# A decoder of twelve sub-layers on one core: the write of a normalised tile moved behind the next residual, and keys prepared first

## The chip, the cores and the metric

The kernel runs on one core of a Trainium2 chip, as one program. The metric is device time in microseconds (us). The kernel before took 2907.35 us, the median of three runs (2907.16, 2907.35, 2910.64). The engines are named as in the profile: PE is TensorE (PEld its weight loads), DVE is VectorE, ACT is ScalarE, POOL is GpSimd, SP is the queue of SyncE that issues DMAs.

## The reference, cut to what matters

Twelve sub-layers follow one another, each as `x = layernorm(x + f(x))` over x of 32 sequences, 64 positions, 256 channels, all in float32. The change touches sub-layer 2 (layer 2 below), which the code names `l1_...`, and sub-layer 5 (layer 5), which it names `l4_...` (the code counts from 0). Both are attention with 16 heads of width 16 and a causal mask:

```python
# sub-layer 2 (l1): queries x, keys and values from the context, 4 kv heads
q, k = rms_norm(x) * q_w, rms_norm(ctx) * k_w        # then rope on both
attn = softmax(causal(q @ k.T / 4)); y = attn @ v @ w_out.T

# sub-layer 5 (l4): a latent context of 64 channels, expanded to keys and values
qp = x @ Wq.T
k, v = split(ctx @ Wkv_expand.T, 2)
attn = softmax(causal(qp @ k.T / 4)); y = attn @ v @ Wout.T

x = (x + y - mean) / sqrt(var + 1e-5)                # after each
```

Sub-layer 6 (`l5`) uses a weight matrix turned into -1, 0, 1 by a threshold; that is computed on DVE while sub-layer 5 runs (`l5_ternary`).

## The kernel before

x stays on chip as 16 tiles (NT) of 128 positions, that is two sequences each; four tiles are a group. A layer is one instruction stream per engine, each written out as a Python loop over t in a fixed order. Engines meet only at semaphores: `L.after("name", n)` is the state in which n pieces called name are done. There is no planner; the order in which the loops call their parts is the order on each engine. A layer starts when every tile of the one before is written (`x_written`).

A tile passes through these steps, all `core_...` functions: scores on PE (L3519, and L3526 adds the mask), maximum over keys and its subtraction on DVE (L3605, L3612), exp on ACT (L3578), transposes of the weights on PE (L3534) and their copy on ACT (L3585), products with the values on PE (L3554), division on DVE (L3619, L3623), transposes of the result on PE (L3563) and copy on ACT (L3592), output projection on PE (L3570). Then comes the residual on DVE (L3631), statistics and aggregates (L3636, L3643), 1/sqrt(variance) in two small POOL instructions (L3654, L3656), and the write of the normalised tile by DVE (L3648). The products with the values of tile t wait until the residual of tile t - 1 has been read out of PSUM (`r_kept`).

In pass t the engines work on several tiles at once. PE does scores of t + 2, values of t, transposes of t + 1, result and output of t. DVE does the residual of t - 1, max of t + 2, division of t, shift of t + 2, statistics of t - 1, and, last, the write of t - 1. Residual sums and statistics have two buffers each.

In sub-layer 2 (`l1_dve`, L872) DVE also prepares the keys of a group, `keys(g)` (L885 to L902), in every fourth pass, and POOL does the rope of the queries (L940 to L949). In sub-layer 5, eight fills per group, two in each pass, stand between the steps of a tile: `l4_fill` on PE and `l4_take` on ACT. They use two PSUM banks in turn; fill n waits until fill n - 2 has been taken. Of a group's fills, k = 0, 1 turn x (two tiles each), 2, 3 make the queries, 4, 5 the keys, 6, 7 the values. Taking a fill of keys is four ACT instructions, one for each mask of `hmask_q` (L3713). `quad_fills` (L3673) starts with fills 0 to 9 at t = -2, the first eight before the first scores; those of group g are done in passes 4g - 6 to 4g - 3. The eighth fill also releases a DMA that swaps halves of the values (`l4_sync`). On ACT, the takes of a pass come ahead of the exp of tile t + 2. At t = 6 DVE computes the ternary weights, behind its write.

Of the kernel before, what the change touches and what calls it, by code (L numbers as in the profile page):

```python
# [17 lines left out]
ACT = mybir.ActivationFunctionType  # L18
# [4 lines left out]
P = 128  # L23
NT = TOK // P
# [847 lines left out]
def l1_dve(dve, m, L):  # L872
    w = m.w
    dve.wait_ge(m.s_w[1], 16 * m.n_w[1])
    gains = w["l1_gain"][:, :].rearrange("p (h d) -> p h d", d=HD)
    turned = w["l1_turned"][:, :].rearrange("p (h d) -> p h d", d=HD)
    dve.tensor_tensor(m.tabc, gains, w["l1_cos"][:, :].unsqueeze(1).to_broadcast([P, 20, HD]), ALU.mult).then_inc(L.s("tab_part"), 1)
    dve.tensor_tensor(m.tabs, turned, w["l1_sin"][:, :].unsqueeze(1).to_broadcast([P, 20, HD]), ALU.mult).then_inc(L.s("tab_part"), 1)
    dve.wait_ge(*L.after("tab_part", 2))

    def keys(g):
        ctx = w["l1_ctx"][:, 4 * g:4 * g + 4, :].rearrange("p t (v d) -> p t v d", d=HD)
        st = m.cst[:, g % 2]
        dve.wait_ge(*L.after("csq_ready", g + 1))
        dve.tensor_reduce(st[:, 0, :], m.k1.rearrange("p t v d -> p t (v d)"), AX.X, ALU.add).then_inc(L.s("css_ready"), 1)  # L885
        dve.wait_ge(*L.after("css_ready", g + 1))
        dve.tensor_scalar(st[:, 1, :], st[:, 0, :], 1.0 / DC, 1e-5, ALU.mult, ALU.add).then_inc(L.s("cms_ready"), 1)
        dve.wait_ge(*L.after("crms_ready", g + 1))
        dve.tensor_tensor(m.k0.rearrange("p t v d -> p t (v d)"), w["l1_ctx"][:, 4 * g:4 * g + 4, :],
                          st[:, 2, :].unsqueeze(2).to_broadcast([P, 4, DC]), ALU.mult).then_inc(L.s("k_normed"), 1)  # L890
        dve.wait_ge(*L.after("k_normed", g + 1))
        dve.tensor_tensor(m.k1, m.k0, m.tabc[:, 16:20, :].unsqueeze(1).to_broadcast([P, 4, 4, HD]), ALU.mult).then_inc(L.s("k_cos"), 1)
        for half in range(2):
            at, other = slice(8 * half, 8 * half + 8), slice(8 - 8 * half, 16 - 8 * half)
            ins = dve.tensor_tensor(m.k2[:, :, :, at], m.k0[:, :, :, other], m.tabs[:, 16:20, at].unsqueeze(1).to_broadcast([P, 4, 4, 8]), ALU.mult)
        ins.then_inc(L.s("k_sin"), 1)
        dve.wait_ge(*L.after("k_sin", g + 1))
        dve.wait_ge(*L.after("k_cos", g + 1))
        if g >= 2:
            dve.wait_ge(*L.after("qkT_ready", 4 * g - 4))  # L900
        for v in range(4):
            ins = dve.tensor_tensor(m.kr[:, g % 2, :, v * 64:(v + 1) * 64].rearrange("p t (n d) -> p t n d", n=4),  # L902
                                    m.k1[:, :, v, :].unsqueeze(2).to_broadcast([P, 4, 4, HD]),
                                    m.k2[:, :, v, :].unsqueeze(2).to_broadcast([P, 4, 4, HD]), ALU.add)
        ins.then_inc(L.s("k_roped"), 1)

    def mean_square(T):
        dve.wait_ge(*L.after("xss_ready", T + 1))
        if T >= 8:
            dve.wait_ge(*L.after("rms_ready", T - 7))  # L910
        dve.tensor_scalar(m.rms[:, T % 8, 1:2], m.rms[:, T % 8, 0:1], 1.0 / D, 1e-5, ALU.mult, ALU.add).then_inc(L.s("ms_ready"), 1)

    for t in range(-6, NT + 1):
        if t >= 1:
            core_residual(dve, m, L, t - 1)
        if 0 <= t + 2 < NT:
            core_max(dve, m, L, t + 2)
        if 0 <= t < NT:
            core_norm(dve, m, L, t)
        if 0 <= t + 2 < NT:  # L920
            core_shift(dve, m, L, t + 2)
        if t >= 1:
            core_stats(dve, m, L, t - 1)
            core_aggr(dve, m, L, t - 1)
        if (t + 6) % 4 == 0 and t + 6 < NT:
            keys((t + 6) // 4)
        if 0 <= t + 5 < NT:
            mean_square(t + 5)
        if t >= 1:
            core_write(dve, m, L, t - 1)  # L930


def l1_pool(pool, m, L):
# [382 lines left out]
def l4_dve(dve, m, L):  # L1316
    for t in range(-2, NT + 1):
        if t >= 1:
            core_residual(dve, m, L, t - 1)
        if t + 2 < NT:  # L1320
            core_max(dve, m, L, t + 2)
        if 0 <= t < NT:
            core_norm(dve, m, L, t)
        if t + 2 < NT:
            core_shift(dve, m, L, t + 2)
        if t >= 1:
            core_stats(dve, m, L, t - 1)
            core_aggr(dve, m, L, t - 1)
            core_write(dve, m, L, t - 1)
        if t == 6:  # L1330
            l5_ternary(dve, m.next, L)

# [2260 lines left out]
def core_max(dve, m, L, t, causal=False):  # L3595
    scores = pair_of(m, t).rearrange("p g (r k) -> p (g r) k", k=S)
    dve.wait_ge(*L.after("scores_ready", t + 1))
    if t >= 2:
        dve.wait_ge(*L.after("pT_ready", t - 1))
    if causal:  # L3600
        pr = m.pr[:, t % 2, :].rearrange("p (r k) -> p r k", k=S)
        dve.tensor_tensor(pr, scores, m.causal[:, :].unsqueeze(1).to_broadcast([P, 16, S]), ALU.add).then_inc(L.s("scores_kept"), 1)
        dve.wait_ge(*L.after("scores_kept", t + 1))
        scores = pr
    dve.tensor_reduce(m.mx[:, t % 2, :], scores, AX.X, ALU.max).then_inc(L.s("max_ready"), 1)  # L3605
# [21 lines left out]
def core_residual(dve, m, L, t, x_of=None):  # L3627
    dve.wait_ge(*L.after("y_ready", t + 1))
    if t >= 2:
        dve.wait_ge(*L.after("x_written", t - 1))  # L3630
    dve.tensor_tensor(m.r[:, t % 2, :], m.flat(7)[:, 0:D], m.x[:, t, :] if x_of is None else x_of, ALU.add).then_inc(L.s("r_kept"), 1)  # L3631


def core_stats(dve, m, L, t):
    dve.wait_ge(*L.after("r_kept", t + 1))
    dve.bn_stats(m.bn[:, t % 2, :], m.r[:, t % 2, :]).then_inc(L.s("stats_ready"), 1)  # L3636
# [9 lines left out]
def core_write(dve, m, L, t):  # L3646
    dve.wait_ge(*L.after("rstd_ready", t + 1))
    dve.tensor_scalar(m.x[:, t, :], m.r[:, t % 2, :], m.stat[:, t % 2, 0:1], m.stat[:, t % 2, 2:3], ALU.subtract, ALU.mult)\  # L3648
       .then_inc(L.s("x_written"), 1)
# [30 lines left out]
def l4_fill(pe, m, L, n):  # L3680
    w, g, k = m.w, n // 8, n % 8
    out = m.flat(4 + n % 2)
    if n >= 2:
        pe.wait_ge(*L.after("fill_kept", n - 1))
    if k == 2:
        pe.wait_ge(*L.after("fill_kept", n))
    if k < 2:
        for q in range(2):
            for h in range(2):
                ins = pe.transpose(out[:, h * 256 + q * P:h * 256 + (q + 1) * P], m.x[:, 4 * g + 2 * k + q, h * P:(h + 1) * P], m.ident[:])  # L3690
    elif k < 4:
        for h in range(2):
            ins = pe.matmul(out, w["l4_wq"][:, h, (k - 2) * P:(k - 1) * P], m.xT[:, h, :], start=(h == 0), stop=(h == 1))
    elif k < 6:
        ins = pe.matmul(out, w["l4_wkv"][:, (k - 4) * P:(k - 3) * P], w["l4_ctxT"][:, g * 512:(g + 1) * 512], start=True, stop=True)
    else:
        for q in range(2):
            at = (4 * g + 2 * (k - 6) + q) * P
            ins = pe.matmul(out[:, q * D:(q + 1) * D], w["l4_ctxT"][:, at:at + P], w["l4_wkv"][:, D:2 * D], start=True, stop=True)
    ins.then_inc(L.s("fill_ready"), 1)  # L3700


def l4_take(act, m, L, n):
    g, k = n // 8, n % 8
    src = m.flat(4 + n % 2)
    act.wait_ge(*L.after("fill_ready", n + 1))
    if k < 2:
        act.copy(m.xT[:, :, k * 256:(k + 1) * 256], src.rearrange("p (h t) -> p h t", h=2)).then_inc(L.s("fill_kept"), 1)
    elif k < 4:
        act.copy(m.qT[:, g % 2, k - 2, :], src).then_inc(L.s("fill_kept"), 1)  # L3710
    elif k < 6:
        for r in range(4):
            ins = act.activation(m.km[:, g % 2, k - 4, r, :], src, ACT.Copy, scale=m.w["hmask_q"][:, r:r + 1])  # L3713
        ins.then_inc(L.s("fill_kept"), 1)
    else:
        act.copy(m.vn[:, g % 2, 2 * (k - 6):2 * (k - 5), :].rearrange("p q (h c) -> p q h c", c=SUMW)[:, :, :, 0:HD],
                 src.rearrange("p (q h d) -> p q h d", q=2, d=HD)).then_inc(L.s("fill_kept"), 1)
# [638 lines left out]
```

## Time and profile before

| what | value |
|---|---|
| median of three runs | 2907.35 us |
| the profiled execution | 2906.39 us |
| its span, first to last instruction | 2904.5 us |
| mean granted clock of PE in it | 0.931 |
| PE busy | 2552.1 us, 88% |
| DVE busy | 1778.1 us, 61% |
| ACT busy | 1158.8 us, 40% |
| POOL busy | 834.3 us, 29% |
| sub-layer 2, 169.0 to 306.3 | 137.3 us, PE busy 108.20, clock 0.85 |
| sub-layer 5, 722.1 to 874.9 | 152.8 us, PE busy 130.09, clock 0.91 |

Busy is the time in which an engine executes an instruction. The clock is the share of full speed that the throttle granted to PE: 1 stands for 2.4 GHz, and half for 1.2 GHz; a value between the two is a mean over stretches at either. A time in square brackets behind an instruction is idle time of its engine just before it, with the line that ended it. Each layer's times are read within its own stage.

### The profile page before, as it was taken

To read this page: it belongs to the slowest core of one execution; us is meant where nothing else is said; L and a number is where in the kernel's file an instruction comes from. 1 tells how busy PE (TensorE), PEld (TensorE's weight loads), DVE (VectorE), ACT (ScalarE), POOL (GpSimd) and SP (SyncE) were. 2 spreads that over 40 slices of the span, in tenths; PEclk is the share of its full clock that TensorE was granted. 3 is DMA by queue.
4 is the path that set the end of the run, shared out by engine and by line. 5 is a ranking of instruction groups with operands and counts; after the bars stand their busy time and mean duration, and the time that the engine had idled before them with its cause. 6 is when DMAs were issued, how large, how long until landed. Compare 5 with 4: busy or idle time off the path is not lost.

```text
span 2904.5 us, 57252 instructions
## 1 busy us (share of the span) xinstructions
PE 2552.1 (88%) x23322; PEld 1635.9 (56%) x23322; DVE 1778.1 (61%) x3078; ACT 1158.8 (40%) x1939; POOL 834.3 (29%) x909
## 2 busy tenths in 40 slices
PE   6868389797988799999999997999996998978896
PEld 3546348565555466666666665445544555646674
DVE  3767434476454699899899994455553124657424
ACT  4446120253531566666666664011112112556310
POOL 1344200111010366666576562000000000213214
PEclk9979579998998999999999998999997999989898
DMA  2010560100002333333333333000000001000242
GB/s 86 2 36 2 157 162 1 24 17 13 17 18 76 106 105 106 102 110 109 96 111 108 110 89 119 6 1 3 1 1 0 19 0 41 19 23 3 70 146 80
DMA packets 103081, 166.57 MB, mean 57 GB/s; under 512 B 23138, under 2 KB 56644, under 8 KB 101572
## 3 DMA queue, kind: packets, MB, share of 16 engines
q1 hardware_dynamic: 100516, 156.08, 18.3%
q0 software_dynamic: 2304, 6.82, 0.8%
q8 instruction: 187, 3.06, 0.4%
q14 instruction: 74, 0.61, 0.1%
HBM read 144.63 MB, written 11.53 MB: 54 GB/s over the span
## 4 chain that ended last, share of the span: by engine, by line
PE 71%; DVE 10%; issue 4%; ACT 3%; DMA 2%; POOL 2%; SPq 1%; DVEq 0%; POOLq 0%; ACTq 0%
PE banks L2438 8%; PE banks L2398 7%; PE banks L2393 7%; PE banks L2819 5%; PE banks L1701 4%; PE banks L3223 4%; PE banks L2833 3%; PE banks L1945 3%; PE banks L2427 2%; PE banks L2885 2%; PE banks L3570 2%; PE banks L2413 2%; PE banks L3233 2%; PE banks L3534 2%; PE banks L3554 2%
## 5 line engine op out<-in xcount | busy, mean ns | idle before, releaser
L2532 DVE SCALAR_TENSOR_TENSOR work<-banks,weights,work 128x496 f32<-128x496 f32 (+2 forms) x408 | 297.7, 732 | 67.0 <-ACT work L2491 48.2
L2438 PE MATMUL banks<-work 128*128 128x256 f32 x1024 | 248.6, 386 | 1.0 <-DVE work L2621 1.0
L2398 PE MATMUL banks<-work,weights 128*128 128x512 f32 x512 | 242.2, 596 | 3.3 <-ACT work L2496 3.3
L2393 PE MATMUL banks<-work,weights 128*128 128x512 f32 x512 | 242.6, 596 | 0.1
L2675 POOL TENSOR_TENSOR work<-work 128x512 f32<-128x512 f32 x128 | 184.0, 1437 | 138.0 <-PE banks L2427 136.9
L2686 POOL TENSOR_TENSOR work<-work 128x512 f32<-128x512 f32 x124 | 170.3, 1373 | 117.0 <-ACT work L2511 116.8
L2438 PEld LDWEIGHTS banks<-work 128*128 128x128 f32 x1024 | 184.3, 190 | 26.0 <-issue 1.0
L3019 DVE TENSOR_TENSOR work<-banks,weights 128x1024 f32<-128x1024 f32 x96 | 116.6, 1221 | 124.1 <-PE banks L2819 124.1
L2398 PEld LDWEIGHTS banks<-work,weights 128*128 128x128 f32 x512 | 97.8, 191 | 127.1 <-issue 122.9
L2658 POOL TENSOR_TENSOR work<-work 128x512 f32<-128x512 f32 x128 | 144.7, 1131 | 56.8 <-DMA work<-decay_rows 56.7
L2491 ACT ACTIVATE work<-banks,weights 128x512 f32<-128x512 f32 x128 | 98.8, 772 | 134.0 <-PE banks L2393 133.9
L3654 POOL TENSOR_SCALAR work<-work 128x1 f32<-128x1 f32 x112 | 26.1, 233 | 411.0 <-DVE work L3643 411.0
L2580 DVE TENSOR_SCALAR work<-work 128x512 f32<-128x512 f32 x128 | 138.1, 1079 | 3.0 <-POOL work L2658 3.0
L2393 PEld LDWEIGHTS banks<-work,weights 128*128 128x128 f32 x512 | 97.2, 191 | 70.3 <-issue 64.0
L3585 ACT COPY work<-banks 128x1024 f32<-128x1024 f32 x64 | 64.7, 1011 | 175.4 <-PE banks L3534 175.4
L2621 DVE TENSOR_TENSOR work<-work 128x512 f32<-128x512 f32 x128 | 128.8, 1006 | 4.4
L3123 POOL TENSOR_TENSOR work<-work,mhalf 128x1 f32<-128x1 f32 x16 | 8.8, 550 | 403.7 <-DVE work L3057 403.7
L3605 DVE TENSOR_REDUCE work<-banks 128x16 f32<-128x1024 f32 x64 | 78.1, 1220 | 69.1 <-PE banks L3526 62.4
L3223 PE MATMUL banks<-work,weights 128*128 128x512 f32 x256 | 116.7, 600 | 1.2 <-ACT work L3954 1.2
L2612 DVE SCALAR_TENSOR_TENSOR work<-work,weights,banks 128x256 f32<-128x256 f32 x256 | 110.7, 472 | 9.9 <-PE banks L2427 1.4
L1701 PE MATMUL banks<-work 128*128 128x256 f32 x512 | 112.5, 383 | 3.0 <-DVE work L1811 3.0
L2496 ACT ACTIVATE work<-banks 128x512 f32<-128x512 f32 x128 | 76.4, 597 | 86.5 <-PE banks L2398 86.2
(446 smaller groups left out, 5352.3 us busy)
## 6 DMA issues: line engine op xcount, KB each, us to landing
weights<-in_mamba_in SPq DMA_DIRECT2D x128, 258.5 KB, 3.2
work<-decay_rows SPq DMA_DIRECT2D x256, 128.0 KB, 3.0
weights<-in_mamba_out SPq DMA_DIRECT2D x128, 129.0 KB, 2.1
work<-in_moe_w1v SPq DMA_DIRECT2D x12, 768.0 KB, 13.9
weights<-in_moe_w SPq DMA_DIRECT2D x16, 352.0 KB, 3.5
work<-in_moe_w SPq DMA_DIRECT2D x12, 384.0 KB, 15.2
work<-work SPq DMA_DIRECT2D x16, 272.0 KB, 4.0
work<-work SPq DMA_DIRECT2D x32, 68.0 KB, 2.1
```

The costliest lines, as they stand in the source:

```text
L1701: ins = pe.matmul(m.flat(T % 8)[:, 0:D], m.big[:, T % 2, q * P:(q + 1) * P], m.yw[:, q, :], start=(q == 0), stop=(q == NS - 1))
L2393: ins = pe.matmul(X, ring[:, 0, k, :], m.xsT[:, k, g, :], start=(k == 0), stop=(k == 1))
L2398: ins = pe.matmul(G, ring[:, 1, k, :], m.xsT[:, k, g, :], start=(k == 0), stop=(k == 1))
L2438: ins = pe.matmul(m.flat(6 + t // 2)[:, (t % 2) * D:(t % 2 + 1) * D], of_tile(m.h4[:, n % 4, :], t), m.wos[:, n % 2, :], start=(c == 0 and ...
L2532: ins = dve.scalar_tensor_tensor(y3[:, :, shift:S], x3[:, :, 0:S - shift], tap[:, 3 - shift:4 - shift], y3[:, :, shift:S], ALU.mult, ALU.add)
L2580: dve.tensor_scalar(m.ed[:, n % 8, :], m.ed[:, n % 8, :], 0.0, None, ALU.min).then_inc(L.s("capped"), 1)
L2621: dve.tensor_tensor(m.h4[:, n % 4, :], m.h2, m.g2[:, n % 5, :], ALU.mult).then_inc(L.s("hid4_kept"), 1)
L2658: pool.tensor_tensor(m.ed[:, n % 8, :].rearrange("p (t e i) -> p t e i", t=4, e=2), m.rows[:, n % 4, :].rearrange("p (t e i) -> p t e i", ...
L2675: pool.tensor_tensor(m.sx[:, n % 3, :].rearrange("p (t e i) -> p t e i", t=4, e=2), m.ed[:, n % 8, :].rearrange("p (t e i) -> p t e i", t= ...
L2686: pool.tensor_tensor(acc, acc, m.sq[:, n % 2, :], ALU.add).then_inc(L.s("sq_summed"), 1)
L2819: ins = pe.matmul(m.flat(n % 2), m.weff[:, kk, 6 * (q % 4) + k, :], m.xsT[q // 4 % 2][:, kk, :], start=(kk == 0), stop=(kk == 1))
L3223: ins = pe.matmul(m.flat(2 * side + n % 2), w["l8_gu"][:, k, side * 1024 + c * P:side * 1024 + (c + 1) * P], m.xsT[:, g, k, :], start=(k = ...
```

## The change

In both layers DVE's write of tile t - 1 leaves the end of pass t and comes in pass t + 1, behind the residual of tile t. The last write follows the loop. In sub-layer 5 the order of a group's fills becomes keys, x, queries, values; the wait for both halves of x moves with the queries to k = 4. The start-up's `fill_kept` of 6 ahead of the first scores stays as it is.

```diff
@@ l1_dve
     for t in range(-6, NT + 1):
         if t >= 1:
             core_residual(dve, m, L, t - 1)
+        if t >= 2:
+            core_write(dve, m, L, t - 2)
         if 0 <= t + 2 < NT:
             core_max(dve, m, L, t + 2)
...
         if 0 <= t + 5 < NT:
             mean_square(t + 5)
-        if t >= 1:
-            core_write(dve, m, L, t - 1)
+    core_write(dve, m, L, NT - 1)
@@ l4_dve
         if t >= 1:
             core_residual(dve, m, L, t - 1)
+        if t >= 2:
+            core_write(dve, m, L, t - 2)
         if t + 2 < NT:
             core_max(dve, m, L, t + 2)
...
             core_aggr(dve, m, L, t - 1)
-            core_write(dve, m, L, t - 1)
         if t == 6:
             l5_ternary(dve, m.next, L)
+    core_write(dve, m, L, NT - 1)
@@ l4_fill
-    if k == 2:
+    if k == 4:
         pe.wait_ge(*L.after("fill_kept", n))
     if k < 2:
+        ins = pe.matmul(out, w["l4_wkv"][:, k * P:(k + 1) * P], w["l4_ctxT"][:, g * 512:(g + 1) * 512], start=True, stop=True)
+    elif k < 4:
         for q in range(2):
             for h in range(2):
-                ins = pe.transpose(out[:, h * 256 + q * P:h * 256 + (q + 1) * P], m.x[:, 4 * g + 2 * k + q, h * P:(h + 1) * P], m.ident[:])
-    elif k < 4:
+                ins = pe.transpose(out[:, h * 256 + q * P:h * 256 + (q + 1) * P], m.x[:, 4 * g + 2 * (k - 2) + q, h * P:(h + 1) * P], m.ident[:])
+    elif k < 6:
         for h in range(2):
-            ins = pe.matmul(out, w["l4_wq"][:, h, (k - 2) * P:(k - 1) * P], m.xT[:, h, :], start=(h == 0), stop=(h == 1))
-    elif k < 6:
-        ins = pe.matmul(out, w["l4_wkv"][:, (k - 4) * P:(k - 3) * P], w["l4_ctxT"][:, g * 512:(g + 1) * 512], start=True, stop=True)
+            ins = pe.matmul(out, w["l4_wq"][:, h, (k - 4) * P:(k - 3) * P], m.xT[:, h, :], start=(h == 0), stop=(h == 1))
```

`l4_take` is permuted in the same way: k = 0, 1 are now the four masked copies of the keys, 2, 3 the copy of the turned x, 4, 5 the copy of the queries.

## Rows read from the trace of the kernel before

**Rows 1.** Windows: stretch, length, busy time and instructions of each engine, clock, DMA share, GB/s

```profile
722.10:739.64 17.54, 13.39 (x28) 6.36 (x28) 0.01 (x1) 7.45 (x13) 1.91 (x1) 0.69 0.06 15
739.64:751.56 11.92, 11.89 (x90) 6.75 (x89) 4.90 (x4) 4.41 (x6) 0.00 (x0) 0.78 0.20 48
751.56:758.89 7.33, 7.33 (x115) 4.57 (x114) 2.94 (x4) 4.56 (x8) 0.00 (x0) 1.00 0.01 2
758.89:767.46 8.57, 7.42 (x119) 5.32 (x119) 4.30 (x8) 6.77 (x12) 0.79 (x2) 1.00 0.01 3
767.46:773.77 6.31, 6.03 (x119) 4.87 (x119) 3.88 (x7) 2.99 (x6) 0.59 (x2) 1.00 0.38 92
773.77:782.09 8.32, 8.32 (x119) 5.45 (x118) 4.62 (x9) 3.44 (x6) 1.00 (x3) 1.00 0.01 2
804.30:819.97 15.67, 11.48 (x119) 7.45 (x118) 9.36 (x20) 3.44 (x6) 1.00 (x3) 0.78 0.01 2
```

**Rows 2.** Waits in sub-layer 5: waiter, releaser, total us, times, longest

```profile
PE banks L3534 <- ACT work L3578: 3.5, 3, 1.1
```

**Rows 3.** Order of time, sub-layer 5, keys and values passes: start, us, instruction, idle before

```profile
757.15 4.74 ACT L3713 ACTIVATE work<-banks,sb_c_hmask_q 128x512 f32<-128x512 f32 x8
...
762.89 1.09 PE L3534 MATMUL banks<-ident,work 128*128 128x128 f32 x8 [1.15 <-ACT work L3578]
```

**Rows 4.** Order of time, sub-layer 5, around the ternary weights

```profile
803.36 0.18 DVE L3643 BATCH_NORM_AGGREGATE work<-work 128x2 f32<-128x6 f32 x1
...
804.87 0.69 DVE L4004 SCALAR_TENSOR_TENSOR weights<-weights 128x512 f32<-128x512 f32 x1
...
809.89 0.41 DVE L3631 TENSOR_TENSOR work<-banks,x 128x256 f32<-128x256 f32 x1
...
810.46 1.90 PE L3554 MATMUL banks<-work 64*64 64x17 f32 x64 [4.19 <-DVE work L3631]
```

**Rows 5.** Waits in sub-layer 2

```profile
PE banks L3554 <- DVE work L3631: 9.6, 4, 4.0
```

**Rows 6.** Order of time, sub-layer 2, an ordinary pass

```profile
256.63 1.13 PE L3570 MATMUL banks<-weights,work 128*128 128x256 f32 x4 [0.45 <-ACT work L3592]
...
257.87 0.73 POOL L940 TENSOR_TENSOR work<-x,work 128x256 f32<-128x256 f32 x1
257.94 0.81 DVE L3648 TENSOR_SCALAR x<-work 128x256 f32<-128x256 f32 x1 [0.94 <-POOL work L3656]
...
258.55 0.93 POOL L943 TENSOR_TENSOR work<-x,work 128x128 f32<-128x128 f32 x2
...
258.67 0.41 DVE L3631 TENSOR_TENSOR work<-banks,x 128x256 f32<-128x256 f32 x1
...
259.72 1.23 DVE L3605 TENSOR_REDUCE work<-banks 128x16 f32<-128x1024 f32 x1 [0.65 <-PE banks L3526]
```

**Rows 7.** Order of time, sub-layer 2, behind the keys of a group

```profile
244.27 0.40 DVE L3648 TENSOR_SCALAR x<-work 128x256 f32<-128x256 f32 x1
...
244.59 0.41 DVE L3631 TENSOR_TENSOR work<-banks,x 128x256 f32<-128x256 f32 x1
```

**Rows 8.** Order of time, sub-layer 5, one of the last passes

```profile
861.80 0.41 DVE L3648 TENSOR_SCALAR x<-work 128x256 f32<-128x256 f32 x1 [1.00 <-POOL work L3656]
862.13 0.42 DVE L3631 TENSOR_TENSOR work<-banks,x 128x256 f32<-128x256 f32 x1
```

**Rows 9.** Order of time, the start of sub-layer 5

```profile
725.38 6.63 PE L3693 MATMUL banks<-work,weights 128*128 128x512 f32 x8 [1.24 <-ACT work L3708]
...
739.65 1.13 PE L3519 MATMUL banks<-work 64*64 64x256 f32 x8
...
743.27 1.91 PE L3690 MATMUL banks<-ident,x 128*128 128x128 f32 x8
...
745.99 1.06 ACT L3578 ACTIVATE work<-work 128x1024 f32<-128x1024 f32 x1 [0.18 <-DVE work L3612]
...
747.10 1.09 PE L3534 MATMUL banks<-ident,work 128*128 128x128 f32 x8
```

More of the change, by code:

```diff
@@ L3707, in l4_take @@
     if k < 2:
-        act.copy(m.xT[:, :, k * 256:(k + 1) * 256], src.rearrange("p (h t) -> p h t", h=2)).then_inc(L.s("fill_kept"), 1)
+        for r in range(4):
+            ins = act.activation(m.km[:, g % 2, k, r, :], src, ACT.Copy, scale=m.w["hmask_q"][:, r:r + 1])
+        ins.then_inc(L.s("fill_kept"), 1)
     elif k < 4:
-        act.copy(m.qT[:, g % 2, k - 2, :], src).then_inc(L.s("fill_kept"), 1)
+        act.copy(m.xT[:, :, (k - 2) * 256:(k - 1) * 256], src.rearrange("p (h t) -> p h t", h=2)).then_inc(L.s("fill_kept"), 1)
     elif k < 6:
-        for r in range(4):
-            ins = act.activation(m.km[:, g % 2, k - 4, r, :], src, ACT.Copy, scale=m.w["hmask_q"][:, r:r + 1])
-        ins.then_inc(L.s("fill_kept"), 1)
+        act.copy(m.qT[:, g % 2, k - 4, :], src).then_inc(L.s("fill_kept"), 1)
     else:
```

## The prediction, written before the changed kernel was run

> **What bounds the kernel now.** I read the stage windows first, then the waits of layers 2 and 5, then the order of time inside single tiles. Call a tile's pass the time from one block of scores on TensorE to the next. In layer 5 a pass comes in four kinds, by what is prepared beside it for the next group [rows 1]: keys 7.33 us, values 8.57, transposes of x 6.31, queries 8.32. TensorE is busy for 7.33, 7.42, 6.03 and 8.32 of them at a granted clock of 1.00, so TensorE bounds the loop; what the change can win is what TensorE waits. There are four such places.
>
> - Values pass: the transposes of the weights (L3534) wait 1.15 us for ScalarE, in three passes, 3.5 us together [rows 2, 3]. The exp they need stands on ScalarE behind eight masked key copies (4.74 us, the same rows).
> - The pass with the ternary weights (804.30 to 819.97): 15.67 us where a queries pass takes 8.32. TensorE waits 4.19 us for the residual [rows 4], and the rest, 15.67 - 8.32 - 4.19 = 3.16 us, is the clock: 0.78 in that window against 1.00 [rows 1].
> - Layer 2: 9.6 us in four waits for the residual [rows 5], two of 4.0 beside the keys of a group, the other two in the last tiles.
> - The start of layer 5: 17.54 + 11.92 us at clocks of 0.69 and 0.78 [rows 1].
>
> **The deferred write, ordinary passes.** In layer 2 the out product ends at 256.63 + 1.13 = 257.76; DVE is then waiting for rstd, writes for 0.81 us from 257.94, and the residual starts at 258.67 [rows 6]. Behind the change the residual starts near 257.85, the write near 258.2. But DVE then waits 0.65 us for the scores before its max at 259.72, and the product with the values stands on TensorE behind those same scores: earlier residual, nothing won. Forecast 0. If the write is as long as now it ends near 259.0, some 0.7 us before the max, so nothing is lost either. Bounds: no gain, for the reason given; loss up to 1.0 us in each of ten passes (below).
>
> **The deferred write, where the residual is late.** In the two passes with keys of a group in layer 2, write and residual follow each other at 244.27 and 244.59 [rows 7]: 0.32 us each, 2 x 0.32 = 0.64 us. In each layer's last passes the write waits 1.00 us for POOL and stands 0.33 us ahead of the late residual at 862.13 [rows 8]; I take 0.4 us, of a write's 0.41 and that 0.33. It is paid back by the write of tile 14, which now stands between the last residual and its statistics, 0.41 us at most. Net 0 in each layer, bounds +0.3 and -0.1.
>
> **The deferred write, ternary pass.** Aggregates end at 803.36 + 0.18 = 803.54; the wait for rstd and the write put the first ternary instruction at 804.87 [rows 4]. With both gone the block starts 1.33 us earlier; it takes 809.89 - 804.87 = 5.02 us, unchanged, and so the residual comes 1.33 us earlier. The write comes behind it, and the next max is late by nothing that matters, since TensorE has yet to do the products of the values.
>
> **Keys first: the loop.** The eight fills of a group are the same 8 pieces of work, on the same engines; only keys go from places 5, 6 to 1, 2. No DMA is moved: the swap of the values goes out behind the eighth fill before and after. So passes 0 to 9 change from keys, values, x, queries, keys, values, x, ternary with queries, keys, values to queries, values, keys, x, queries, values, keys, ternary with x, queries, values. The wait behind the key copies stays 1.15 us, but falls into the pass behind keys. One of the now two such places is the ternary pass, where TensorE waits for the residual anyway and the exp is long done. That pass: the keys pass ahead of it is 7.33 - 6.31 = 1.02 us longer than the x pass that stood there, in which DVE's block already runs. The wait shrinks from 4.19 to 4.19 - 1.33 - 1.02 = 1.84 us. The exp ends 11.3 us into the keys pass (copies begin 5.6 us into it and take 4.74, exp about 1), the products of the values 7.33 + 1.8 + 1.84 + 1.1 = 12.1 us into it: covered, by 0.8.
>
> Before: 3 x 7.33 + 3 x 8.57 + 2 x 6.31 + 8.32 + 15.67 = 84.31 us. After, with the clock held: queries 3 x 8.32, values 3 x 7.42, keys 2 x 7.33, x with its wait 6.31 + 1.15, ternary with x 6.31 + 1.84, together 77.49. Gain 6.8 us. In it is the 3.16 us of clock. Which end: a wait of 4.19 us dropped the clock, waits of 1.15 did not [rows 1, 2]; 1.84 is nearer to 1.15, so I take the held clock. Lower end 6.8 - 3.16 = 3.6.
>
> The Trainium skill (TensorE: Matmul & The Clock Gate, What's actually happening) says that the window in which activity is judged is free-running, so that the point at which the clock turns shifts from run to run. By it neither the 3.16 nor the start-up term below is certain in either direction, and work that has merely moved in time can pay or save a little anywhere; the trace shows slow stretches, but one execution cannot show that shift.
>
> **Keys first: the start of layer 5.** Unknown, bounded step by step [rows 1, 3, 9]. Before: scores at 739.65 on the low clock, 3.62 us to 743.27; exp at 745.99; first transposes 747.10; pass 0 at 751.56. After: ScalarE starts near 724.2 on the key copies and ends 4.74 us later, 728.9. The second turn of x needs that bank: a turn, a copy and the waits, about 1.8, to 730.7. Query products 6.63 us on the low clock, to 737.4, or near 736.2 if the clock rises in them; value products and their wait to 738.0, on the high clock. Scores then last half of 3.62, to about 740. But now the keys of the second group stand ahead of the first exp on ScalarE: copies from about 741.0 to 745.8, exp to 746.9, transposes there instead of 747.10, and behind them only 1.1 us of turns instead of query products: pass 0 at 749.2, gain 2.4. TensorE idles some 3 us ahead of the transposes, and the low clock would give back up to 2 of it. If the clock is low throughout, scores start at 741.0, end at 744.7, the copies end at 751.2, and pass 0 starts at 756: loss 4.5. I take +1.0, since dense query products come right ahead of the scores now, which in the loop run at 1.00.
>
> **Sum.** Layer 2: 0.6. Layer 5: 1.0 + 6.8. Together 8.4 us. The profiled execution took 2906.39 us around a span of 2904.5, so it would take 2898.0; against the median of 2907.35, 0.96 above it, **2899.0 us**.
>
> **Rivals.**
> 1. The clock falls in the ternary pass after all, or the start is slow. For it: the start is at 0.69 and 0.78 now; against it: three waits of 1.15 leave 1.00. Fall alone: 8.4 - 3.2 = 5.2, 2902.2 us; with the slow start as well 5.2 - 1.0 - 4.5 = -0.3, 2907.7.
> 2. The order of the fills only moves its waits, and the ternary pass gets only the 1.33: 0.6 + 1.3 = 1.9 us, 2905.4. For it: there is still a key copy ahead of an exp for every group but the first; against it: one of these is ahead of the very first exp, one under the ternary block.
> 3. DVE's write is held by POOL. In layer 2 it takes 0.81 us beside POOL's tensor_tensor of 0.73, and 0.41 alone. It would now come up to the next ones. Held past both halves (258.55 + 0.92) and the sum behind them (0.73), it ends near 260.7 and the max is 1.0 us late; ten passes have such work, 10 us, net -1.8: 2909.2. It decides from where the write ends later than 259.72. The Trainium skill (SBUF — State Buffer, Who interferes with whom) says so: one pair of ports is locked for the whole instruction, and issue order decides who is blocked. The 0.81 agrees. After one POOL instruction the write would still be in time.
> 4. Slower: the key copies ahead of the first exp starve TensorE in the start so far that the clock stays low through pass 0. Price: the slow start 4.5 instead of +1.0, and a queries pass of 8.32 us of full work at half clock, about 7 more: 8.4 - 1.0 - 4.5 - 7.0 = -4.1, 2911.5; with the ternary fall 2914.6. It decides if the first transposes start later than about 750. Against it: behind 743.27 the clock rose within one such stretch.
>
> **How the numbers follow.** Forecast 0.60 (its own range 2896 to 2902.5), rival 1 0.20, rival 2 0.08, rival 3 0.05, rival 4 0.04, and 0.03 for a larger gain by a luckier clock. The range 2895 to 2906 takes in rival 2 and most of rival 1. About 0.2% (5.8 us, 2901.5 and 2913.2) can be told from no change: faster holds the forecast almost whole (0.57), half of rival 1 (0.09) and the last case, 0.69; slower 0.04; the rest 0.27.
>
> **What would show it.** Values passes in layer 5 without a wait of L3534 and near 7.4 us, one wait of 1.15 in the x pass at t = 3; the ternary wait near 1.8 with the transposes behind it at 1.1 and not 1.9 us; the first transposes of layer 5 near 747 to 748; in layer 2 two waits near 3.7 and a max that never waits for a write. The forecast is wrong if the ternary pass keeps a clock of 0.78, or if the first exp comes past 748.

## The result, and the profile after

| | before | changed |
|---|---|---|
| runs | 6 | 6 |
| median | 2909.71 us | 2893.72 us |
| lowest to highest | 2907.16 to 2911.57 | 2889.45 to 2898.28 |

The ratio is 0.9946, 95% interval 0.9933 to 0.9959, which is 11.9 to 19.5 us: 16.0 us faster on the medians, where 8.4 were forecast. The direction was right, about half of the size was forecast, and the time lies 1.3 us below the range. The median of the kernel before is now that of six runs and 2.4 us above the 2907.35 that the forecast set off from; so of the 7.6 us of gain that the forecast lacks, 5.3 are in the changed kernel's time. A later comparison of the same two kernels gave 0.9960 (0.9944 to 0.9976), 7.0 to 16.3 us, and that interval contains the 8.4.

The profiled execution took 2891.23 us, its span 2889.3. In the page's first lines the counts of instructions are those of before. ACT and POOL are busy as long as before to 0.3 us, DVE 2.4 us less, and PE, with the same 23322 matmuls, 12.3 us less, at a mean granted clock of 0.935 instead of 0.931.

```profile
span 2889.3 us, 57252 instructions
...
PE 2539.8 (88%) x23322; PEld 1627.5 (56%) x23322; DVE 1775.7 (61%) x3078; ACT 1158.5 (40%) x1939; POOL 834.4 (29%) x909
```

The windows of the changed kernel in layer 5, columns as in [rows 1]: the start in two parts, then the passes 0 to 3 (queries, values, keys, x) and pass 7, the one with the ternary weights.

```profile
712.54:729.37 16.83, 13.95 (x29) 6.40 (x29) 0.00 (x0) 7.55 (x13) 1.91 (x1) 0.59 0.06 16
729.37:740.34 10.97, 7.72 (x85) 4.64 (x85) 4.90 (x4) 7.33 (x12) 0.00 (x0) 1.00 0.22 52
740.34:748.66 8.32, 8.32 (x118) 5.45 (x118) 2.94 (x4) 4.50 (x8) 0.00 (x0) 1.00 0.01 2
748.66:756.01 7.35, 7.35 (x120) 5.32 (x119) 3.88 (x7) 3.62 (x6) 0.79 (x2) 1.00 0.01 3
756.01:763.34 7.33, 7.33 (x115) 4.57 (x114) 4.21 (x8) 3.60 (x7) 0.79 (x2) 1.00 0.33 79
763.34:770.87 7.53, 6.10 (x119) 4.88 (x118) 4.20 (x8) 6.34 (x12) 0.79 (x2) 1.00 0.00 0
793.88:802.15 8.27, 6.25 (x120) 4.80 (x119) 7.06 (x15) 6.35 (x12) 0.79 (x2) 1.00 0.01 2
```

The values pass is 7.35 us and PE is busy in all of it; the wait has gone to the x pass (7.53, where x alone took 6.31). The ternary pass takes 8.27 instead of 15.67, at a clock of 1.00. Its rows, in order of time, answer to [rows 4]:

```profile
791.91 0.18 DVE L3646 BATCH_NORM_AGGREGATE work<-work 128x2 f32<-128x6 f32 x1
792.01 0.66 DVE L4007 SCALAR_TENSOR_TENSOR weights<-weights 128x512 f32<-128x512 f32 x1
...
797.00 0.41 DVE L3634 TENSOR_TENSOR work<-banks,x 128x256 f32<-128x256 f32 x1
797.34 0.40 DVE L3651 TENSOR_SCALAR x<-work 128x256 f32<-128x256 f32 x1
...
797.57 1.12 PE L3557 MATMUL banks<-work 64*64 64x17 f32 x64 [1.73 <-DVE work L3634]
```

The ternary block starts as the aggregates end, the write stands behind the residual, and the products of the values wait 1.73 us instead of 4.19 and take 1.12 instead of 1.90.

In layer 2 an ordinary pass is 6.31 us, as before. This order of time answers to [rows 6]:

```profile
255.29 0.42 DVE L3634 TENSOR_TENSOR work<-banks,x 128x256 f32<-128x256 f32 x1 [0.81 <-PE banks L3573]
255.35 0.73 POOL L941 TENSOR_TENSOR work<-x,work 128x256 f32<-128x256 f32 x1
255.63 0.60 DVE L3651 TENSOR_SCALAR x<-work 128x256 f32<-128x256 f32 x1
...
256.04 0.92 POOL L944 TENSOR_TENSOR work<-x,work 128x128 f32<-128x128 f32 x2
...
257.21 1.23 DVE L3608 TENSOR_REDUCE work<-banks 128x16 f32<-128x1024 f32 x1 [0.98 <-PE banks L3529]
```

The residual no longer waits for the write. The write ends at 256.23, though POOL's next instruction has begun at 256.04; the max waits for the scores as before, and begins 0.98 us behind the write. Nothing is won and nothing lost here, as forecast.

What was not forecast is the end of layer 2. Two windows, the first of the kernel before, from tile 14's products with the values to the end of the layer, the second the same stretch of the changed kernel:

```profile
290.38:306.30 15.92, 10.48 (x148) 7.77 (x148) 5.09 (x15) 1.66 (x3) 2.37 (x6) 0.52 0.01 2
```

```profile
287.41:301.35 13.94, 8.12 (x148) 5.97 (x149) 4.99 (x16) 1.66 (x3) 2.37 (x6) 0.69 0.01 2
```

The same 148 matmuls, 1.98 us less, and the clock 0.52 against 0.69. The rows of the kernel before at the start of its window, which the experiments below come back to:

```profile
290.38 1.42 PE L3554 MATMUL banks<-weights,work 64*64 64x17 f32 x64 [1.06 <-DVE work L3631]
291.73 1.97 PE L3534 MATMUL banks<-ident,work 128*128 128x128 f32 x8
```

Between these two profiled executions layers 3 and 4, which nobody touched, also differ by 4.6 us in favour of the changed kernel, and the layers behind 5 by 2.9 us against it. That asked for more than one profile of each kernel.

### The profile page after: what moved, and what is told of

Same layout as the page of the kernel before. It is cut to its first block, busy times and chain, and to the rows that moved or that the text cites. A ratio compares the mean times of both kernels' runs of the same rounds, so it can differ in the third digit from the quotient of the medians.

```text
span 2889.3 us, 57252 instructions
## 1 busy us (share of the span) xinstructions
PE 2539.8 (88%) x23322; PEld 1627.5 (56%) x23322; DVE 1775.7 (61%) x3078; ACT 1158.5 (40%) x1939; POOL 834.4 (29%) x909
## 3 DMA queue, kind: packets, MB, share of 16 engines
HBM read 144.63 MB, written 11.53 MB: 54 GB/s over the span
## 4 chain that ended last, share of the span: by engine, by line
PE 73%; DVE 10%; issue 4%; ACT 3%; POOL 2%; DMA 2%; DVEq 0%; SPq 0%; POOLq 0%; ACTq 0%
PE banks L2441 8%; PE banks L2396 8%; PE banks L2401 7%; PE banks L2822 5%; PE banks L1704 4%; PE banks L3226 4%; PE banks L2836 3%; PE banks L1948 3%; PE banks L2430 2%; PE banks L3573 2%; PE banks L2888 2%; PE banks L2416 2%; PE banks L3236 2%; PE banks L3537 2%; PE banks L3557 2%
## 6 DMA issues: line engine op xcount, KB each, us to landing
work<-decay_rows SPq DMA_DIRECT2D x256, 128.0 KB, 3.0
```

## The experiments

A layer's length runs here from SP's first weight load at its start to that of the next layer; a pass is as in the prediction, and the last stretch of a layer is what lies behind the scores of tile 15. All are worked out from the starts in the traces. A ratio stands on all runs of a kernel, but a length of a layer is that of one profiled execution; the kernel before, the changed one and the last one below have two profiles each, the others one.

### A second profile of the kernel before

> The kernel before, unchanged, for a second profile. If the differences of 1 to 3 us that the changed kernel shows in layers that the change does not touch (3, 4, 6, 7, 10) come from where the clock turns, the layers of this profile differ from those of the first by as much, among them layer 2. If they are caused by the change, the two profiles of before agree within 0.3 us in each layer.

No edit. Lengths of some layers in us, beside the first profile of before and that of the changed kernel:

```
layer              2      3      4      5     6      7     10
first profile    143.5  228.3  187.6  152.9  38.0  876.9  153.7
second profile   141.9  225.1  186.1  158.4  39.1  877.2  154.8
changed          138.2  225.2  186.1  144.3  39.3  878.2  154.7
```

The differences in the untouched layers 3, 4, 6 and 10 are those of before with itself. And layer 5 differs by 5.5 us between two executions of the same kernel. Most of it sits in passes 1 (values) and 2 (x), 4.8 us; the start is 0.9 shorter, the ternary pass 0.3 and the passes from 10 to the end 1.3 longer. Windows of passes 1 and 2 in the second profile:

```profile
751.11:762.64 11.53, 10.38 (x120) 6.79 (x119) 4.30 (x8) 7.36 (x12) 0.79 (x2) 0.72 0.03 8
762.64:770.83 8.19, 7.91 (x120) 5.82 (x119) 3.88 (x7) 2.40 (x5) 0.73 (x2) 0.76 0.26 63
```

They were 8.57 and 6.31 at 1.00 in [rows 1]. In order of time:

```profile
755.11 1.09 PE L3534 MATMUL banks<-ident,work 128*128 128x128 f32 x8 [1.15 <-ACT work L3578]
756.13 1.95 PE L3699 MATMUL banks<-weights 64*128 64x256 f32 x4
758.01 0.69 PE L3563 MATMUL banks<-ident,work 128*128 128x128 f32 x2
758.63 2.07 PE L3699 MATMUL banks<-weights 64*128 64x256 f32 x4
760.63 2.08 PE L3570 MATMUL banks<-weights,work 128*128 128x256 f32 x4
```

The wait is 1.15 us, the same as in the first profile. The transposes behind it still take 1.09; from 756.13 on the products run at half the clock (1.95 us where they took 1.13), through the next pass's scores. So the wait of 1.15 can cost 1.15 or 6.0 us (11.53 + 8.19 - 7.42 - 6.31 = 5.99). The prediction had taken from one execution that it leaves the clock alone.

### The three parts alone

Each is the kernel before with only this part of the diff. Layer 2's write:

```diff
@@ l1_dve only
+        if t >= 2:
+            core_write(dve, m, L, t - 2)
...
-        if t >= 1:
-            core_write(dve, m, L, t - 1)
+    core_write(dve, m, L, NT - 1)
```

> Layer 2's deferred write alone. By the steps of the prediction: two waits of 3.98 us become 3.66, the wait of the last passes shrinks by 0.4, the write ahead of the last statistics costs 0.2 to 0.4; layer 2 is 0.6 to 0.9 us shorter and the kernel within 0.05% of before. Rival: the earlier residual lets the PE clock stay up in the last passes of layer 2 in each execution, then layer 2 is 3 to 5 us shorter and the kernel 3 to 8 us faster.

Ratio 0.9992 (0.9977 to 1.0006), 2906.72 against 2910.15 us: not told from no change by its time. By its trace, layer 2 took 138.5 us, as in the changed kernel, with its last stretch at 20.8 us. That is the rival's 3 to 5 us for layer 2. Its 3 to 8 us for the whole kernel are not shown: the interval goes from 1.7 us slower to 6.7 faster.

Layer 5's write, the same edit in `l4_dve`:

> Layer 5's deferred write alone. The wait in the ternary pass shrinks by 1.33 us to 2.86; the rest of layer 5 stays. If 2.86 us of idle still lets the clock fall: 1.5 us faster. If the clock holds: 4.5 us faster, with the transposes behind the wait at 1.1 us. The waits of 1.15 us in the values passes stay.

Ratio 0.9988 (0.9974 to 1.0002), 2908.50 us, which is not told from no change either. The ternary pass is 14.34 us, 15.67 - 1.33. This is the clock falling behind a wait of 2.8, and the first of the two cases:

```profile
807.72 1.91 PE L3556 MATMUL banks<-work 64*64 64x17 f32 x64 [2.77 <-DVE work L3633]
809.56 1.97 PE L3536 MATMUL banks<-ident,work 128*128 128x128 f32 x8
```

In this execution the clock also fell behind the 1.15 of pass 5 (11.43 us), and not behind those of passes 1 and 9 (8.58 us each).

Layer 5's order of fills, in `l4_fill` and `l4_take`:

> Layer 5's order of fills alone. Start of layer 5 about 1.6 us shorter, the waits of 1.15 us in two values passes gone (2.3), the ternary wait 4.19 - 1.02 = 3.17 us. Sum 4.9 us if the clock falls in the ternary pass as before, 8.1 if it holds. Rival (the order only moves its waits): no gain outside noise.

Ratio 0.9974 (0.9957 to 0.9991), 2903.99 us, 7.6 us on the ratio, with an interval from 2.6 to 12.5 that excludes neither the 4.9 nor the 8.1. The trace has the low case: the wait is 3.17 us as worked out, and the clock fell.

```profile
808.05 1.91 PE L3554 MATMUL banks<-work 64*64 64x17 f32 x64 [3.17 <-DVE work L3631]
809.89 1.97 PE L3534 MATMUL banks<-ident,work 128*128 128x128 f32 x8
```

The pass took 11.80 us, 6.31 + 3.17 + 2.32. From the start to pass 9 this profile is 5.0 us shorter than the first of before, where 4.9 were expected; behind pass 9 it is 3.4 us longer, with the clock at half from the wait of 1.06 on, so that the whole of layer 5 took 151.2. The rival that the order only moves its waits is out: passes 1, 5 and 9 were 7.34 to 7.35, one wait of 1.15 was left in pass 3.

### The changed kernel once more

> The changed kernel, unchanged, for a second profile and more times. If layer 2's 138 us and its last passes (from the scores of tile 15 on) of 20.9 us instead of 23.4 come from the change, they come again; if by chance, they lie between 138 and 143.5. Layer 5: start, passes and end as in the first profile, 144 us, as long as the clock holds in the two waits left; if it falls in one of them, 147 to 149. Ratio to before 0.994 to 0.996.

2894.22 us against 2907.31 in this comparison, ratio 0.9960 (0.9944 to 0.9976). Layer 2 138.5, its last stretch 20.8; layer 5 144.3, every pass within 0.03 us of the first profile. What comes from the change came again; layer 3 was 228.6 this time.

### What carries the gain at the end of layer 2

Only the last writes deferred:

```diff
@@ l1_dve
+        if t >= 14:
+            core_write(dve, m, L, t - 2)
...
-        if t >= 1:
+        if 1 <= t <= 12:
             core_write(dve, m, L, t - 1)
+    core_write(dve, m, L, NT - 1)
```

> Before, with layer 2's write deferred from pass 14 on alone, so the wait ahead of tile 14's products with the values is 0.61 us instead of 1.06 and the two waits behind the keys stay at 3.98. Theory (the PE clock falls one wait earlier in the last passes of before): the stretch from tile 15's scores to the end of layer 2 is 20.9 us, not 23.4, and the passes behind the keys stay at 11.4 to 12.2. Rival (the gain of the last passes needs the whole deferral, or is chance): 23.0 to 23.4.

The passes behind the keys stayed at 11.65 and 11.53, and the last stretch was 19.9 us, even below 20.9.

And work added in the wait, order of the other engines untouched:

```diff
@@ l1_pe, in front of core_pv
+        if t == NT - 2:
+            for u in range(8):
+                pe.transpose(m.flat(4)[:, u % 4 * P:(u % 4 + 1) * P], m.ident[:], m.ident[:])
```

> Before, with eight transposes of the identity into a free bank put on TensorE ahead of tile 14's products with the values in layer 2, work of 1.1 us that nobody reads, in a wait of 1.06. No order or wait of the other engines changes. Theory (only the clock carries the gain of the last passes): the stretch from tile 15's scores to the end is shorter than 23.4 though work was added, down to 21.3. Rival (it is the residual's and the write's place on DVE): 23.4 or more.

```profile
288.07 1.04 PE L821 MATMUL banks<-ident 128*128 128x128 f32 x8
289.29 1.12 PE L3557 MATMUL banks<-weights,work 64*64 64x17 f32 x64 [0.19 <-DVE work L3634]
290.35 1.09 PE L3537 MATMUL banks<-ident,work 128*128 128x128 f32 x8
```

The last stretch was 20.2 us, 3.2 less than before, with 1.04 us of useless work more and the residual no earlier (6.88 us behind the scores of tile 15, as in before). The transposes behind the products took 1.09 us; in before 1.97. So it is the clock: the deferred write wins there because it shortens a wait, and this work, put into the wait, does it as well. Both edits have one profile, but the stretch hardly varies: all six profiles of kernels with layer 2 as before gave 23.2 to 23.5, the two of the changed kernel and that of layer 2's write alone 20.8 to 20.9.

### The waits of 1.15 us taken away in the kernel before

```diff
@@ l4_act
+        early = t >= 0 and len(fills) > 0 and fills[0] % 8 == 4
+        if early:
+            core_exp(act, m, L, t + 2)
         for n in fills:
             l4_take(act, m, L, n)
-        if t + 2 < NT:
+        if t + 2 < NT and not early:
             core_exp(act, m, L, t + 2)
```

> Before, with one edit in layer 5: in a keys pass ScalarE does the exp ahead of the eight key copies, order of the fills and writes as before. It takes away the three waits of 1.15 us and nothing else. Theory (these waits cost more than their length, since behind them the clock sometimes falls): no values pass above 7.5 us, layer 5 at 149.5 us (152.9 - 3 x 1.15) in this profile and not 153 to 158, and the kernel 3.5 us faster than a run without such a fall, 5 to 9 on the median. Rival (the clock falls in these passes for a reason of its own): one values pass of 10 us or more stays, layer 5 at 155.

Ratio 0.9981 (0.9971 to 0.9992), 2909.74 against 2915.13 us: 5.5 us, 2.3 to 8.5. The three waits alone are 3.5, which this interval contains, so the time by itself does not show that more than their length was won; that is read from the profiles. The values passes were 7.35, 7.34 and 7.34, layer 5 148.4 us. Five profiles of before's layer 5 (the kernels with another edit in layer 2 alone among them) gave 152.9, 158.4, 158.4, 158.5 and 152.9. In this profile neither the waits nor a fall of the clock is left in the values passes. The same holds for the six profiles of kernels with the fills reordered, where every values pass is 7.34 or 7.35; with the waits in place, the clock fell behind one of them in four of six profiles. That its 148.4 is near the 149.5 worked out is chance in part: the ternary pass took 14.33 with its wait unchanged at 4.20, 1.3 us less than the 15.67 of the first profile, by a shorter fall of the clock, the start was 0.9 shorter and the passes from 10 on 1.4 longer.

### Layer 5's two parts together

The kernel before, with all of the diff but `l1_dve`.

> Layer 5's two changes together, layer 2 as before. Theory (the two keep the clock up in the ternary pass only together: the wait is 1.7 us with both, 2.9 and 3.2 with one): layer 5 is 144.3 us, layer 2 as before at 142 to 143.5; 8.5 to 14 us faster than before by which start the compared runs had, the median 11 to 12. Rival (layer 5's gain is the sum of the single ones): layer 5 at 149 to 150.

Layer 5 took 145.8 us, not the sum of the single parts. Against the mean of the five profiles, 156.2, the order alone won 5.0 and the write alone 1.6, together 6.6; both in one kernel win 10.4 here and 11.9 in the changed kernel's two profiles. Falls of the clock elsewhere in the two single profiles are part of that difference, so it is read better in the ternary pass itself: 15.8 us in the mean of the five, 14.3 with the write, 11.8 with the order, and 9.4, 8.3 and 8.3 with both, where the sum would leave 10.3. The ratio 0.9975 (0.9960 to 0.9989) is 7.3 us, 3.2 to 11.6: the 11 to 12 expected for the median lie at the upper end of the interval. In this execution pass 0 took 9.02 instead of 8.32, and the ternary pass 9.39: behind its wait of 1.74 the transposes took 1.52. The clock was held there in two of three profiles.

### The three waits that are left, spread

The changed kernel with three more edits. `keys(g)` of layer 2 in four parts, one a pass, over the four passes ahead of their use (two groups); in layer 5's keys passes the exp ahead of the key copies, at the start between the two; the ternary weights in six parts.

```diff
@@ l1_dve (l1_act and l1_pool follow: squares and power of the group in pass 4g - 8)
-        if (t + 6) % 4 == 0 and t + 6 < NT:
-            keys((t + 6) // 4)
+        if t == -6:
+            for part in range(4):
+                keys(0, part)
+        if t == -2:
+            for part in range(4):
+                keys(1, part)
+        if t >= 0 and 2 <= (t + 8) // 4 < GROUPS:
+            keys((t + 8) // 4, t % 4)
@@ l4_dve
-        if t == 6:
-            l5_ternary(dve, m.next, L)
+        if 4 <= t < 10:
+            l5_ternary(dve, m.next, L, t - 4)
```

> The changed kernel, and the three waits that are left taken away: layer 2's keys of groups 2 and 3 in four parts over four passes, layer 5's exp ahead of the key copies in a keys pass (and between the two at the start), the ternary weights in six parts over passes 4 to 9. Theory: 2 x 3.66 us and the slow clock behind them, 2 x 4.8 in layer 2; 1.15, 1.73 and about 1.0 at the start in layer 5; 13 us faster than the changed kernel, ratio to before about 0.990. Rival (DVE has no room for the parts and the max comes later in each pass): passes of layer 2 above 6.31 us, gain under 5.

2875.89 us where the changed kernel had 2894.22 in the same comparison, 18.3 us less; ratio to before 0.9896 (0.9880 to 0.9911). Two windows, layers 2 and 5:

```profile
162.00:289.40 127.40, 99.03 (x1824) 73.25 (x1824) 87.38 (x186) 74.61 (x165) 63.52 (x116) 0.90 0.07 22
700.80:841.30 140.50, 125.18 (x1876) 84.14 (x1876) 72.09 (x139) 68.63 (x105) 16.04 (x33) 0.93 0.08 20
```

Layer 2 lost 11.1 us against 138.5 (every pass from t = 2 on is 6.30 to 6.32 us) and layer 5 3.8 against 144.3: 14.9, near the 13 expected. The rest of the 18.3, 3.4 us, is not explained by these two layers.

> The kernel with the waits spread, once more, beside the other two on one chip: ratio to before 0.988 to 0.991, layer 2 at 127.4 us and layer 5 at 140.5 as in its first profile.

Ratio 0.9882 (0.9868 to 0.9897), layer 2 128.0, layer 5 139.8. The kernel is 1.0 and 1.2% faster than before in its two comparisons, and 0.6% faster than the changed kernel in the one that has both. The profiled execution of this second time took 2891.57 us, the other three 2880 to 2881; in it the untouched layer 3 took 232.6 us, where the first profile had 225.2.

## Why the prediction was wrong, point by point

**What came as worked out.** The passes 0 to 9 of layer 5 in the changed kernel: 77.48 us (740.34 to 817.82), forecast 77.49. The ternary wait 1.73, forecast 1.84, the transposes behind it at 1.09, the clock held. One wait of 1.15 in the x pass. The start of layer 5, forecast +1.0 within +2.4 and -4.5: 29.39 us to pass 0 before (722.17 to 751.56), 27.77 after (712.57 to 740.34), +1.6 against the first profile and +1.1 against the mean of five. The first transposes wait 3.02 us for the exp behind the key copies, as expected, and then run at full clock:

```profile
738.14 1.09 PE L3537 MATMUL banks<-ident,work 128*128 128x128 f32 x8 [3.02 <-ACT work L3581]
```

Against the one profiled execution layer 5 gave 8.5 us, where 7.8 were forecast. Against the mean of the five profiles of before it gave 11.9, in these parts:

```
layer 5, us           before, mean of 5   changed   gain   forecast
start, to pass 0             28.89         27.80     1.09     1.0
passes 0 to 9                87.39         77.48     9.91     6.8
pass 10 to the end           39.94         39.05     0.89     0
```

**The first step that failed.** "Waits of 1.15 did not [drop the clock]", and with it the base of the sum. It was read from three waits of one execution. In three of the five profiles of before's layer 5 one such wait is followed by half clock through the rest of its pass and into the next, 4.8 us more. Passes 0 to 9 of before are 84.3 us in the first profile, which the sum set off from, and 87.4 in the mean: a term of 3.1 us that the sum put at nothing, 2.9 of it behind the waits of 1.15 and 0.2 in the ternary pass. The prediction itself said that the point at which the clock turns shifts from run to run, and let that into the range alone; three waits of one trace counted as proof of a mechanism with two outcomes.

**The second.** "Net 0 in each layer" for the last passes. In layer 2 the wait of pass 14 went from 1.06 to 0.61, which is 0.45 us, and the last write gave 0.2 back (2.73 us from the last residual to the end of the layer, 2.54 before); but the clock then stayed up for one pass longer, some 2.2 us. Together the last stretch is 2.5 us shorter, in each of three profiles. In layer 5 net 0 holds against the first profile only (39.1 us from pass 10 to the end before and after), not against the mean of five, 39.9.

**The third** is the smallest. The waits behind the keys of layer 2 went from 3.98 to 3.66 as forecast; their two passes became 1.1 us shorter together than the mean of the six profiles of before (11.10 + 11.12 against 23.31), not 0.64, again by where the clock falls behind them.

**The sum made good.** Layer 5: 156.2 - 144.3 = 11.9. Layer 2: 142.4 us (six profiles of it unchanged) against 138.4 (three): 4.0, which is 2.5 + 1.1 and 0.4 of its start, which has two lengths of its own in the kernel before, 33.4 and 32.1 to 32.4 us. Together 15.9 us, measured 16.0. That the two agree to 0.1 is luck: the second comparison gave 11.6 us on its ratio, and layer 2's write alone and layer 5's two parts, timed for themselves, gave 2.3 and 7.3. The two profiled executions alone, 15.2, agree by luck too: there layers 3 and 4 gave 4.6 and the layers behind 5 took 2.9.

**The rivals.** 1, the clock falls in the ternary pass: it does with 4.19, 2.77 and 3.17 us of wait, and did not with 1.73 in two profiles (in a third, with 1.74, it cost 1.1). 2, the order only moves its waits: refuted by the passes of 7.35. 3, POOL holds the write: the write took 0.60 us, not 0.81, and ended 0.98 us ahead of the max. (Its sum was also off by 0.2: 8.4 - 10 is -1.6, not -1.8.) The Trainium skill (SBUF — State Buffer, Who interferes with whom) has the second to issue blocked for the whole of the first instruction, and the prediction took the 0.81 to agree. The rows do not bear that out in full. POOL's tensor_tensor was the first in both kernels and ended at 258.60 before and 256.08 after; a write of 0.4 us begun only then would have ended at 259.0 and 256.5, and the write ended at 258.75 and 256.23. 4, a start starved by the key copies: the idle of 3.02 us was there, the clock was 1.00 in that window.

**What stays open.** Why the clock falls behind one wait of 1.15 us and not behind the next of the same length, in the same kernel. The traces show that it goes with something set before the wait. In the two profiles with 152.9 us the clock last rose 6.6 and 6.7 us ahead of pass 0, with 29.4 us to pass 0; in the three with 158.4 and 158.5 it rose 7.9 to 8.0 us ahead, with 28.5. The profile of layer 5's write alone, at 8.0 and 28.5, kept the clock in pass 1 and lost it in pass 5, so this does not settle the outcome. The wait of 1.15 that the reordered fills leave in pass 3 was followed by full clock in all four profiles that have it. The sentence of the Trainium skill that the point at which the clock turns shifts from run to run (TensorE: Matmul & The Clock Gate, What's actually happening) fits that; no experiment here varied where that point lies, so it is not shown.

## What to carry to other kernels

On a PE-bound stretch a wait of PE can have two prices: its length, and sometimes the slow clock behind it, which here was four times the length. Take a second and third profile of the same kernel before summing, and price each wait by all its outcomes. Layer 5, whose length differed between profiles of one kernel, was where short waits were expensive; taking them away there, like covering one with work at the end of layer 2, paid more than their length. Put what an engine does in one block (keys of a group, a weight preparation, a batch of copies) into parts that fit the slack of each pass: that gave 18.3 us on top of the change, whose own gain in the same comparison was 13.1.

## What the runs showed of the hardware

- A wait of PE of 1.15 us, between products with the values and transposes, was followed by full clock (passes of 8.57 and 6.31 us) or by half clock for some 10 us (11.53 and 8.19), in the same kernel.
- Eight transposes that nobody reads, put into a wait of 1.06 us, kept the clock up for longer and made the last stretch of layer 2 3.2 us shorter (20.2 against 23.4).
- DVE's write of 128x256 took 0.81, 0.60 or 0.40 us by what POOL was doing when it began: 0.81 when POOL's tensor_tensor had begun 0.07 us earlier, 0.60 when it had begun 0.28 us earlier, 0.40 alone.
